# One bank, one turn and two VectorE operations moved in a sparse cross-attention block

## What was changed

The last part of wvo is written to bank 7 in place of bank 4, and the waits on these banks are changed to match. In the loop the turn of a tile of the second norm (ln2_turn) stands at the end of a step, behind weigh, in place of the next step's middle; ScalarE's copy of it stands one operation earlier, VectorE's subtraction ahead of the last top8 round. In the drain VectorE's amt_lo_part(7) and add_att(6) are swapped, a quarter of a key product is moved ahead of join(6), and tile 7 is turned behind the key product of tile 2.

```diff
-            return bank[(4, 5, 6, 4)[d]]
+            return bank[(4, 5, 6, 7)[d]]
 # ScalarE, loop
                 mt_part(i, 0)
+                if i >= 3:
+                    xt_part(NT + i - 3, i - 3, ln2_bank(i - 3))
                 mt_part(i, 1)
                 if i >= 2:
                     amt_hi_part(i - 2)
-                if i >= 3:
-                    xt_part(NT + i - 3, i - 3, ln2_bank(i - 3))
 # VectorE, loop
                 if i >= 2:
                     amt_lo_part(i - 2)
+                if i >= 3:
+                    xt_lo_part(NT + i - 3, i - 3, ln2_bank(i - 3))
                 top8(i - 1, 3)
                 kept_part(i - 1)
                 rinv_part(i - 1)
                 block_part(i, 1)
-                if i >= 3:
-                    xt_lo_part(NT + i - 3, i - 3, ln2_bank(i - 3))
 # VectorE, drain
+            amt_lo_part(7)
             add_att(6)
-            amt_lo_part(7)
 # TensorE, wvo_step of the last part
-                        pe.wait_ge(wvo_lo_ok, 1)
+                        pe.wait_ge(xbias_ok, 1)
 # TensorE, first join
-                    pe.wait_ge(xbias_ok, 1)
+                    pe.wait_ge(wvo_lo_ok, DC)
 # TensorE, first turn_prob
-                    pe.wait_ge(wvo_lo_ok, DC)
+                    pe.wait_ge(wvo_lo_ok, 1)
 # TensorE, loop
                 chunk(i, 3)
-                if i >= 3:
-                    ln2_turn(i - 3)
                 score(i, 0)
...
                 if i >= 1:
                     weigh(i - 1)
+                if i >= 2:
+                    ln2_turn(i - 2)
 # TensorE, drain
-            ln2_turn(5)
-            k_product(0, (0, 1))
+            k_product(0, (0, 1, 2))
             join(6)
-            k_product(0, (2, 3))
+            k_product(0, (3,))
...
             ln2_turn(6)
-            ln2_turn(7)
             for t in range(2, NT):
                 k_product(t, whole)
+                if t == 2:
+                    ln2_turn(7)
                 v_product(t, whole)
```

## What the kernel has to compute

```python
x = x + xattn(layernorm(x), ctx_1024, top_k=32)   # q, k, v, scores, 32 largest kept, softmax, output product
x = x + wave(layernorm(x))                        # q, k, v, gate; convolution along the tokens; output product
x = x + ffn(layernorm(x))                         # ternary weights, 512 -> 2048, gelu, 2048 -> 512
```

## The kernel as it stood

| | |
|---|---|
| median of three runs | 436.06 us |
| profiled execution, own time | 436.07 us |
| its span | 434.3 us |
| granted TensorE clock | 0.998 |
| PE busy | 420.5 us (97%) |
| DVE busy | 267.0 us (61%) |
| ACT busy | 185.8 us (43%) |
| POOL busy | 109.1 us (25%) |

### Its profile

One profiled execution on the slowest core, in us unless ns is written; L12 is line 12 of the kernel. 1 busy time (PEld: TensorE's weight loads), 2 busy tenths in 40 slices (PEclk: granted clock), 3 DMA queues, 4 the chain that ended last, 5 costly groups with the idle time before them and its releaser, 6 DMA issues.

```text
span 434.3 us, 5440 instructions
## 1 busy us (share of the span) xinstructions
PE 420.5 (97%) x1917; PEld 298.7 (69%) x1917; DVE 267.0 (61%) x544; ACT 185.8 (43%) x281; POOL 109.1 (25%) x163
## 2 busy tenths in 40 slices
PE   6999998999999999989999999999999999999996
PEld 2587634454655547568888888877888888888884
DVE  3988666778898889488654636558743333522224
ACT  2653333443456446359764684555421111111110
POOL 3500350000000020000039013342256633333330
PEclk9999999999999999999999999999999999999999
DMA  7999394899999580528529850300000000200002
GB/s 214 391 230 217 140 193 130 186 221 235 249 241 204 198 322 30 193 94 295 193 49 323 307 193 26 97 0 2 0 2 1 0 2 0 97 2 1 2 0 97
DMA packets 60122, 58.34 MB, mean 134 GB/s; under 512 B 39488, under 2 KB 39488, under 8 KB 59072
## 3 DMA queue, kind: packets, MB, share of 16 engines
q1 hardware_dynamic: 60096, 58.00, 47.3%
HBM read 55.88 MB, written 2.11 MB: 134 GB/s over the span
## 4 chain that ended last, share of the span: by engine, by line
PE 93%; DVE 3%; ACT 1%; issue 1%; DMA 1%; DVEq 0%; SPq 0%; ACTq 0%
PE bank L1283 12%; PE bank L1284 12%; PE bank L1285 12%; PE bank L1699 7%; PE bank L1476 7%; PE bank L1697 7%; PE bank L1683 6%; PE bank L1684 6%; PE bank L1490 6%; PE bank L1290 4%; PE bank L1298 4%; PE bank L1459 3%; PE bank L1397 3%; PE bank L1653 1%; DMA wkraw<-wk 1%
## 5 line engine op out<-in xcount | busy, mean ns | idle before, releaser
L828 ACT ACTIVATE g<-bank,b1c 128x512 f32<-128x512 f32 x32 | 22.0, 688 | 92.0 <-PE bank L1699 92.0
L1263 DVE CAST g_hi<-g 128x512 fp32r<-128x512 f32 x32 | 13.9, 435 | 74.7 <-ACT g L828 74.6
L1697 PE MATMUL bank<-xt_lo,w1s 128*128 128x512 f32 x128 | 50.8, 397 | 0.0
L1699 PE MATMUL bank<-xt_hi,w1s 128*128 128x512 f32 x128 | 50.7, 396 | 0.0
L1683 PE MATMUL bank<-w2s,g_lo 128*128 128x512 f32 x128 | 50.3, 393 | 0.2 <-DVE g_lo L1265 0.2
L1684 PE MATMUL bank<-w2s,g_hi 128*128 128x512 f32 x128 | 50.0, 391 | 0.0
L484 POOL TENSOR_TENSOR ln_rs<-ln_ve,neg_half 128x1 f32<-128x1 f32 x24 | 14.8, 618 | 137.3 <-DVE ln_ve L857 136.9
L531 POOL TENSOR_SCALAR w2s<-w2t 128x512 fp32r<-128x512 int8 x32 | 19.6, 614 | 66.3 <-PE bank L1684 66.3
L553 ACT ACTIVATE xn<-resid,ln_nb,ln_rs 128x512 f32<-128x512 f32 x24 | 19.3, 813 | 27.5 <-POOL ln_nb L486 27.5
L1476 PE MATMUL bank<-mt,qT 128*64 128x512 f32 x128 | 31.0, 605 | 0.0
L1683 PEld LDWEIGHTS bank<-w2s,g_lo 128*128 128x128 f32 x128 | 24.0, 188 | 6.1 <-issue 0.6
(11 more groups left out here) (238 smaller groups left out, 967.6 us busy)
## 6 DMA issues: line engine op xcount, KB each, us to landing
ctx<-ctx SPq DMA_DIRECT2D x10, 1024.0 KB, 8.2
ctxr<-ctx SPq DMA_DIRECT2D x32, 256.0 KB, 5.8
wst<-w1T SPq DMA_DIRECT2D x8, 1024.0 KB, 5.9
ctxr<-ctx SPq DMA_DIRECT2D x6, 1024.0 KB, 8.1
wst<-w2T SPq DMA_DIRECT2D x5, 1024.0 KB, 5.3
wgraw<-wgT SPq DMA_DIRECT2D x4, 1024.0 KB, 5.6
resid<-x SPq DMA_DIRECT2D x4, 512.0 KB, 6.4
wst_a<-w2T SPq DMA_DIRECT2D x2, 1024.0 KB, 5.4
```

The source lines that it names most:

```text
L828: act.activation(g32[:, n % 2, :], bank[n % 2][:, :], ACT.Gelu, bias=b1c[:, n % FC:n % FC + 1], scale=1.0).then_inc(gelu_ok, 1)
L1697: pe.matmul(bank[n % 2][:, :], w1s[:, n % 2, d, :], xt_lo[:, d, half(n // FC)], start=(d == 0), stop=False)
L1699: ins = pe.matmul(bank[n % 2][:, :], w1s[:, n % 2, d, :], xt_hi[:, d, half(n // FC)], start=False, stop=(d == DC - 1))
```

## Forecast, written ahead of the run

The order of TensorE's work, busy for 97% of the span, sets the time, so only its waits can be won: 1.4 + 0.4 + 1.4 - 0.1 = 3.1 us, 436.06 to 433.0 us, 80% between 432.1 and 435.0.

## Timing with the edit

About level: a run takes 0.35% less time than it did.

| | before | after |
|---|---|---|
| median | 435.49 us (435.26 to 436.41, 8 runs) | 434.33 us (433.46 to 434.89, 8 runs) |
| ratio | | 0.9965, 95% interval 0.9956 to 0.9975 |
| profiled execution, own time | 436.07 us | 434.89 us |
| its span | 434.3 us | 433.1 us |
| PE busy | 420.5 us | 420.4 us |

The kernel is faster by 0.35%, about 1.5 us (1.1 to 1.9 us by the interval); the ratio is taken from all the runs, and the two medians alone lie 1.2 us apart. TensorE's work is the same; what changed is its waits. These are the waits of TensorE in the kernel after: line, awaited engine and tile, total us, times, longest.

The account below looks back on a forecast made before the run.

Parts of the forecast that it names:

- The last part of wvo in bank 7 instead of 4: First turned weights: TensorE's single wait on wvo_lo goes and everything behind it moves up, 1.4 us gained.
- The loop gives 0.4 us: Loop over VectorE, GpSimd and ScalarE: four steps at 13.65 us take 54.60 instead of 55.01 us, 0.4 us gained.
- Turning tile 7 behind the key product of tile 2: Drain: the later turn of tile 7 hides TensorE's wait on xn, 1.4 us gained.
- Swapping amt_lo and add_att: Drain: wins nothing, as the last projection needs both; either order ends about 0.4 us late, perhaps 0.1 us lost.
- The strongest way to slower: Loop: VectorE's earlier transposes over GpSimd's statistics stretch four steps to 15.11 us, costing 5.8 us, to 438.8 us; slower given 0.08.

## Looking back

### Why the prediction was right on the loop and wrong on the drain

The measured outcome, 1.5 us faster (ratio 0.9965, interval 0.9956 to 0.9975), is the freed bank, which gave 1.4 us, and the loop's even pace, which gave 0.4 us, less a third of a microsecond for the swap of two VectorE operations in the drain; the later turn of tile 7 gave less than 0.2 us. The forecast was 3.1 us, 433.0 us; the measured 434.33 us lies inside its range of 432.1 to 435.0, but only half of the forecast gain came. That it lies in the range is owed to the range's width, as the account of the drain was wrong.

- *The last part of wvo in bank 7 instead of 4 frees the first turned weights of a wait of 1.4 us, and all behind it moves up.* Right. With this bank changed alone the kernel was 1.6 us faster (1.0 to 2.2), and no other wait grew. The first search of pair 1 came 16.91 us behind that of pair 0 in place of 18.32: VectorE and ScalarE had stood idle for TensorE there (2.40 and 1.28 us ahead of the transposes and the copied scores of pair 1), so they moved up with it.
- *The loop gives 0.4 us and not the 1.7 us that TensorE waited for xt_lo, and the rest is given back at the turn of the last weights.* Right but for the place. The chain from a first search to the next takes 13.65 us: 10.98 us of VectorE's own work without a gap, down to the second norm's statistics, and then 2.67 us over GpSimd's two operations, the normalised tile and the copied scores (both ScalarE). After the change it held this length in every step from pair 2 to pair 6, and with VectorE idle for 1.28 us before the search it is as long as with 0.23 us in the undisturbed step before. Before, two of the four steps took 13.86 us, as TensorE brought the projection late (in one its last product ends at 116.26 us and VectorE's sum of it starts at 116.36, 0.2 us later in the step than in the undisturbed one); twice 0.2 us is what was won. With the loop's moves alone the kernel was 0.5 us faster (0.1 to 0.9). TensorE's lead went into new waits, not at the last turn alone: four of 0.25 us on the copied context, 0.3 us on the tile of the norm, 0.6 us on the last weights.
- *Turning tile 7 behind the key product of tile 2 hides a wait of 1.4 us on its normalised tile, and the time falls by all of it.* This step failed, and it is the main cause of the missing gain: it was to give 1.4 us and gave less than 0.2. The wait was hidden, but TensorE then came 1.19 us too early to the value product of tile 2, whose bank VectorE empties by v_raw; and v_raw stands in VectorE's list behind four subtractions of the gate's weights, which take 2.49 us and which no product reads until 252.1 us, some 60 us later. Before, this was covered by the wait that was taken away: v_raw ended at 192.01 us and the product came at 192.34. With the later turn alone the time did not change (ratio 0.9995, 0.9987 to 1.0004). With the four subtractions moved behind v_raw the changed kernel fell by another 1.1 us by the medians (1.5 us in the traces), to 432.70 us (0.9927 of the kernel before); that is near the forecast, but by an edit which the forecast did not hold. The prediction looked at the wait it removed and not at the next buffer that the same engine comes to.
- *Swapping amt_lo and add_att (the subtraction and the sum that the last projection needs) wins nothing: either order ends about 0.4 us late, and perhaps 0.1 us is lost.* Right in kind, wrong in size: the wait of the last projection grew from 0.42 to 0.77 us. VectorE stands idle for 0.16 us because amt_hi is not there yet when it comes to amt_lo, and the projection then waits for the end of the longer of the two operations, 0.74 us instead of 0.68, and starts 0.15 us behind that end instead of 0.06. With the order put back in the changed kernel the wait was 0.42 us again, and the trace was 0.3 us ahead behind the drain; the time of the runs (0.2 us fewer) is too coarse to show it.
- *The strongest way to slower was that VectorE's transposes, now earlier, run over GpSimd's small statistics and stretch four steps to 15.11 us.* This did not come about. The transposes did move over them: one pair starts at 103.31 us and ends at 104.61. GpSimd's two operations beside it take 0.55 and 0.27 us, against 0.55 and 0.26 before, when VectorE was idle. Beside the subtractions of wk_lo in the last step they take 0.92 and 1.35 us, before the change and after it. The Trainium skill, page "SBUF — State Buffer", section "Who interferes with whom", states that a VectorE instruction with two SBUF inputs contends with GpSimd's reads and one with at most one SBUF input, outside the 2-port modes, does not. The trace agrees: wk_lo has two such inputs (wgraw and wk_hi), the transpose has one (ctxr).

These are the rows of that comparison and of the chain's second part, from the timeline of the kernel after, a step of the loop and then the last:

```profile
101.15 1.94 PE L1476 MATMUL bank<-mt,qT 128*64 128x512 f32 x8
...
103.22 0.15 DVE L857 TENSOR_SCALAR ln_ve<-ln_mv 128x1 f32<-128x1 f32 x1
103.31 1.30 DVE L1106 STREAM_TRANSPOSE mt<-ctxr 128x512 f32<-128x512 f32 x2
103.46 0.55 POOL L484 TENSOR_TENSOR ln_rs<-ln_ve,neg_half 128x1 f32<-128x1 f32 x1 [12.68 <-DVE ln_ve L857]
104.11 0.27 POOL L486 TENSOR_SCALAR ln_nb<-ln_mv,ln_rs 128x1 f32<-128x1 f32 x1
104.47 0.81 ACT L553 ACTIVATE xn<-resid,ln_nb,ln_rs 128x512 f32<-128x512 f32 x1 [2.61 <-POOL ln_nb L486]
105.19 0.67 ACT L637 ACTIVATE s_t<-bank,ctok 128x512 f32<-128x512 f32 x1
...
157.81 0.15 DVE L857 TENSOR_SCALAR ln_ve<-ln_mv 128x1 f32<-128x1 f32 x1
157.88 2.49 DVE L1048 TENSOR_TENSOR wk_lo<-wgraw,wk_hi 128x512 fp32r<-128x512 f32 x4
158.05 0.92 POOL L484 TENSOR_TENSOR ln_rs<-ln_ve,neg_half 128x1 f32<-128x1 f32 x1 [12.74 <-DVE ln_ve L857]
159.07 1.35 POOL L486 TENSOR_SCALAR ln_nb<-ln_mv,ln_rs 128x1 f32<-128x1 f32 x1
160.52 0.81 ACT L553 ACTIVATE xn<-resid,ln_nb,ln_rs 128x512 f32<-128x512 f32 x1 [4.10 <-POOL ln_nb L486]
```

The rows of the first of these steps show one thing more. One link of the chain from search to search is an order and not a need, which the prediction took as given: the copied scores (s_t) do not read the normalised tile (xn), but stand behind it in ScalarE's list. TensorE's last score products end at 103.09 us by the profile, and s_t starts at 105.19, with ScalarE idle for 2.61 us ahead of xn. Whether the step gets shorter with s_t ahead of xn was not tried.

### What to carry to other kernels

A wait that is taken off an engine is won only if the next thing that engine needs is also ready by then: walk its list on from the removed wait, and for each buffer it writes to, find what empties it and what stands ahead of that in the other engine's list. Here 1.2 of 1.4 us went into such a second wait, which the wait before had covered, and moving work that nobody needed yet out of the way gave it back (1.1 us by the medians, 1.5 us in the traces). In a loop over several engines, compare the distance of one operation from step to step. Here the shortest distance, 13.65 us, came in the steps in which TensorE was not late, and a better order of TensorE brought every step to it and none below it. What is left then lies in the lists of the other engines.

### What the runs showed of the hardware

The same two GpSimd operations on 128x1 columns take 0.55 and 0.27 us beside VectorE's transposes and 0.92 and 1.35 us beside its subtractions of two SBUF tiles. From VectorE's ln_ve to ScalarE's normalised tile that is 1.25 us (103.22 to 104.47) in one step and 2.71 us (157.81 to 160.52) in the other, and the last step of the loop is 15.11 us long, before (148.26 to 163.37) and after (146.83 to 161.94), where the others take 13.65. The 1.46 us by which the chain is longer are the 1.46 us by which the step is. That the last step would be as short as the others without these subtractions was not tried.

A wait of TensorE costs more than the list of waits gives for it. From the start of the turn of tile 7 to the start of the value product behind it, it is 1.79 us (189.20 to 190.99) with a listed wait of 1.19 us, and 0.36 us (188.03 to 188.39) without one, in the kernel with the subtractions moved: 1.43 us. The list counts from the end that the profile gives the turn, 0.60 us after its start, and without a wait the next product starts before that end.
